# Slice softmax two steps ahead, token sums one step ahead, in the feed-forwards of layers 0 and 1

## What was changed

In step i, the queues now hold, with n = i + 1 and m = i + 2: in the first half the turn of step m's normalised rows, the token sums, slice tokens and turned slice weights of step n; in the second half the logits, maxima, exponentials and normalisations of step m. Before, all of that was step n's, with only the turn of the rows two steps ahead. The two token sums go to banks 1 and 0 in place of 2 and 0. Before the loop both softmaxes, of steps 0 and 1, are computed. The statistics of the layer norm are made three steps ahead. In layer 0, the product with fcD_w goes to a free part of bank 6 in place of bank 7, the product with silu(z) is formed later (`gate`), the gate's projection comes after the decays, and ScalarE takes the copy of x ahead of the gate's tanh. The diff below has the changed helpers, then layer 1's loop on TensorE, ScalarE and VectorE, then layer 0's on GpSimd, TensorE, ScalarE and VectorE; of the loops it shows the lines added and kept, and those removed are in the kernel above.

```diff
@@ -523,7 +523,9 @@
     if n:
-        pe.wait_ge(s["st_ready"], n)
+        pe.wait_ge(s["xnT_ready"], n)
+    if n >= 2:
+        pe.wait_ge(s["st_ready"], n - 1)
...
@@ -587,8 +589,9 @@
     pe.wait_ge(s["sw_ready"], G4 * n + NT * (b + 1))
+    pe.wait_ge(s["exp_done"], G4 * (n + 1) - b)
     for j in range(NT):
-        last = nc.tensor.matmul(PS[:, 2 - 2 * b, :], core.xn_all[:, n % 2, NT * b + j, :], a.sw[:, NT * b + j, :],
+        last = nc.tensor.matmul(PS[:, 1 - b, :], core.xn_all[:, n % 2, NT * b + j, :], a.sw[:, NT * b + j, :],
...
     act.wait_ge(s["tt_psum"], PAIR * n + b + 1)
-    nc.scalar.activation(a.tt[:, b, :], PS[:, 2 - 2 * b, :], ACT.Copy).then_inc(s["tt_ready"], 1)
+    nc.scalar.activation(a.tt[:, b, :], PS[:, 1 - b, :], ACT.Copy).then_inc(s["tt_ready"], 1)
 def slice_tokens_tensor(core, pe, s, a, n):
     half = H8 // 2
+    if n + 1 < STEPS:
+        pe.wait_ge(s["xnT_ready"], n + 2)
     for b in range(PAIR):
...
@@ -796,43 +801,47 @@
...
                 for i in range(STEPS):
+                    n, m = i + 1, i + 2
                     turned(i)
+                    if m < STEPS:
+                        slices_turn_tensor(core, pe, s, m)
                     heads(i)
+                    if n < STEPS:
+                        token_sums_tensor(core, pe, s, a, n, 0)
                     scores(i)
+                    if n < STEPS:
+                        token_sums_tensor(core, pe, s, a, n, 1)
+                        slice_tokens_tensor(core, pe, s, a, n)
+                        turned_weights_tensor(core, pe, s, a, n, 0)
                     turned_attention(i, 0)
                     turned_attention(i, 1)
+                    if n < STEPS:
+                        for t in range(1, G4):
+                            turned_weights_tensor(core, pe, s, a, n, t)
                     attended(i)
+                    if m < STEPS:
+                        logits_tensor(core, pe, s, a, m, 0)
+                        logits_tensor(core, pe, s, a, m, 1)
                     projected_tensor(core, pe, s, a, i, osT, P_BANKS)
+                    if m < STEPS:
+                        logits_tensor(core, pe, s, a, m, 2)
                     returned_tensor(core, pe, s, a, i, OUT_BANK)
+                    if m < STEPS:
+                        logits_tensor(core, pe, s, a, m, 3)
             @block.scalar
...
@@ -854,42 +863,43 @@
...
                 for i in range(STEPS):
+                    n, m = i + 1, i + 2
                     act.wait_ge(s["stT_psum"], i + 1)
...
+                    if m < STEPS:
+                        slices_turn_scalar(core, act, s, m)
                     heads(i)
+                    if n < STEPS:
+                        token_sums_scalar(core, act, s, a, n, 0)
                     attention(i, 0)
                     attention(i, 1)
+                    if n < STEPS:
+                        token_sums_scalar(core, act, s, a, n, 1)
+                        turned_weights_scalar(core, act, s, a, n, 0)
                     act.wait_ge(s["attnT_psum"], 2 * i + 1)
...
+                    if n < STEPS:
+                        for t in range(1, G4):
+                            turned_weights_scalar(core, act, s, a, n, t)
                     act.wait_ge(s["os_psum"], i + 1)
...
+                    if m < STEPS:
+                        exponentials_scalar(core, act, s, a, m, 0)
                     projected_copy(core, act, nc.scalar.copy, s, a, i, 0, P_BANKS)
+                    if m < STEPS:
+                        for t in range(1, G4):
+                            exponentials_scalar(core, act, s, a, m, t)
             @block.vector
...
@@ -916,48 +926,50 @@
...
                 for i in range(STEPS):
+                    n, m = i + 1, i + 2
+                    if m < STEPS:
+                        slices_scale_vector(core, dve, s, m)
                     dve.wait_ge(s["qk_psum"], 2 * (i + 1))
...
+                    if m + 1 < STEPS:
+                        slices_norm_vector(core, dve, s, m + 1)
                     masked(i)
+                    biased_vector(core, dve, s, a, i)
                     attention(i, 0)
                     attention(i, 1)
+                    if n < STEPS:
+                        slice_tokens_vector(core, dve, s, a, n)
                     dve.wait_ge(s["attnT_psum"], 2 * (i + 1))
...
+                    if m < STEPS:
+                        largest_vector(core, dve, s, a, m, 0)
+                        largest_vector(core, dve, s, a, m, 1)
                     projected_copy(core, dve, nc.vector.tensor_copy, s, a, i, 1, P_BANKS)
+                    if m < STEPS:
+                        normalise_vector(core, dve, s, a, m, 0)
+                        largest_vector(core, dve, s, a, m, 2)
+                        normalise_vector(core, dve, s, a, m, 1)
                     returned_vector(core, dve, s, a, i, OUT_BANK)
+                    if m < STEPS:
+                        largest_vector(core, dve, s, a, m, 3)
+                        normalise_vector(core, dve, s, a, m, 2)
+                        normalise_vector(core, dve, s, a, m, 3)
...
@@ -1094,12 +1106,12 @@
                     pool.wait_ge(s["ms_eps"], i + 1)
...
-                slices_norm_pool(core, pool, s, 0)
-                slices_norm_pool(core, pool, s, 1)
+                for n in range(3):
+                    slices_norm_pool(core, pool, s, n)
                 for i in range(STEPS):
+                    if i + 3 < STEPS:
+                        slices_norm_pool(core, pool, s, i + 3)
                     forward_spread(i)
-                    if i + 2 < STEPS:
-                        slices_norm_pool(core, pool, s, i + 2)
...
@@ -1155,14 +1167,14 @@
...
                                                 start=True, stop=True)
                     last.then_inc(s["g_psum"], 1)
-                    pe.wait_ge(s["z_half"], i + 1)
                     for k in range(KK):
-                        last = nc.tensor.matmul(PS[:, 7, 0:H8], xc[:, k, :], fcd[:, k, :],
+                        last = nc.tensor.matmul(PS[:, 6, N:N + H8], xc[:, k, :], fcd[:, k, :],
...
                     last.then_inc(s["fc_psum"], 1)
                 def scanned(i):
                     pe.wait_ge(s["fc_read"], i + 1)
+                    pe.wait_ge(s["z_half"], i + 1)
                     pe.wait_ge(s["m_ready"], 2 * (i + 1))
                     for h in range(H8):
                         for d in range(2):
...
@@ -1185,67 +1197,79 @@
...
                     last.then_inc(s["os_psum"], 1)
+                def first_half(m):
+                    for t in range(G4):
+                        logits_tensor(core, pe, s, a, m, t)
                 slices_turn_tensor(core, pe, s, 0)
+                first_half(0)
+                slices_turn_tensor(core, pe, s, 1)
                 for b in range(PAIR):
                     token_sums_tensor(core, pe, s, a, 0, b)
                 slice_tokens_tensor(core, pe, s, a, 0)
                 for t in range(G4):
                     turned_weights_tensor(core, pe, s, a, 0, t)
+                first_half(1)
                 for i in range(STEPS):
+                    n, m = i + 1, i + 2
                     turned(i)
+                    if m < STEPS:
+                        slices_turn_tensor(core, pe, s, m)
                     steps_in(i)
                     streams_in(i)
+                    if n < STEPS:
+                        token_sums_tensor(core, pe, s, a, n, 0)
+                    decays(i, 0)
+                    if n < STEPS:
+                        token_sums_tensor(core, pe, s, a, n, 1)
+                    decays(i, 1)
+                    if n < STEPS:
+                        slice_tokens_tensor(core, pe, s, a, n)
                     gate_in(i)
                     streams_out(i)
+                    if n < STEPS:
+                        turned_weights_tensor(core, pe, s, a, n, 0)
                     scanned(i)
+                    if n < STEPS:
+                        for t in range(1, G4):
                             turned_weights_tensor(core, pe, s, a, n, t)
+                    if m < STEPS:
+                        logits_tensor(core, pe, s, a, m, 0)
+                        logits_tensor(core, pe, s, a, m, 1)
                     gated_turned(i)
                     mixed_out(i)
+                    if m < STEPS:
+                        logits_tensor(core, pe, s, a, m, 2)
                     projected_tensor(core, pe, s, a, i, osT, P_BANKS)
+                    if m < STEPS:
+                        logits_tensor(core, pe, s, a, m, 3)
                     returned_tensor(core, pe, s, a, i, OUT_BANK)
             @block.scalar
...
+                def decay(i, d):
+                    for j in range(2):
+                        act.wait_ge(s["d_psum"], 4 * i + 2 * d + j + 1)
+                        nc.scalar.activation(E[:, d, 4 * j:4 * j + 4, :].rearrange("p h t -> p (h t)"),
```

(145 more changed lines are left out.)

92 lines of the change are left out of this document (removed).

## What the kernel has to compute

```python
# both (fx, xm: (B, N, 8 heads, 64) by two linear maps of the normalised x)
sw = softmax((xm @ W_slice.T + b_slice) / temp, axis=-1)          # slice weights
st = einsum('bhnc,bhng->bhgc', fx, sw) / (sw.sum(2) + 1e-05)[..., None]   # slice tokens
ot = mix(st)                                                      # over the 64 slices
out = einsum('bhgc,bhng->bhnc', ot, sw) -> (B, N, 512) @ out_w.T + out_b
# layer 1: mix is attention with 8 heads (W_q, W_k, W_v, softmax over slices)
# layer 0: mix is a bidirectional state-space block: st @ in_w.T gives z, xBC, dt;
#   dt = softplus(dt + dt_bias); xBC = silu(causal_conv3(xBC)); x, B, C from xBC
#   y = scan(exp(dt * -exp(A_log)), dt * B * x, C), forward and backward, shifted by one and added
#   y = y + x * repeat(x @ fcD_w.T + D, 64)
#   yg = y * silu(z); yg = yg * rsqrt(mean(yg ** 2) + 1e-05) * norm_w; return yg @ out_w.T
```

## The kernel as it stood

| | |
|---|---|
| three runs | 6423.12 us median (6405.51 to 6426.92) |
| the profiled execution | 6437.63 us, its span 6435.8 us |
| busy in the span | TensorE 4624.3 us (72%), VectorE 3872.6 (60%), ScalarE 1898.3 (29%), GpSimd 726.0 (11%) |
| layer 0 feed-forward, 1000 to 1300 us of the span | TensorE 255.44 of 300 us, VectorE 170.33, ScalarE 102.17; granted TensorE clock 0.87 |
| layer 1 feed-forward, 1912 to 2457 us | TensorE 409.50 of 545 us, VectorE 308.43, ScalarE 253.78; granted TensorE clock 0.87 |

### Its profile

One profiled execution on the slowest core, in us unless ns is written; L12 is line 12 of the kernel. 1 busy time (PEld: TensorE's weight loads), 2 busy tenths in 40 slices (PEclk: granted clock), 3 DMA queues, 4 the chain that ended last, 5 costly groups with the idle time before them and its releaser, 6 DMA issues. The chain is left out here.

```text
span 6435.8 us, 86738 instructions
## 1 busy us (share of the span) xinstructions
PE 4624.3 (72%) x25942; PEld 3503.7 (54%) x25942; DVE 3872.6 (60%) x18520; ACT 1898.3 (29%) x4853; POOL 726.0 (11%) x957
## 2 busy tenths in 40 slices
PE   5777588888767776999888888888886010268585
PEld 4666366566544544888666666656564010146464
DVE  3333455555335554454788878878787999635223
ACT  2333233333224443455222222233232000012132
POOL 0000000000100000000111101100001000027332
PEclk6555688888888887999899999999898555699798
DMA  1000000000000001000000000000000000001355
GB/s 31 0 0 0 29 1 1 1 1 1 2 8 1 1 1 42 1 1 1 1 1 1 1 1 1 1 2 1 1 1 1 0 1 1 2 8 49 116 169 185
DMA packets 84797, 107.19 MB, mean 17 GB/s; under 512 B 13064, under 2 KB 64912, under 8 KB 84368
## 3 DMA queue, kind: packets, MB, share of 16 engines
q1 hardware_dynamic: 75152, 82.89, 4.3%
q0 software_dynamic: 9216, 19.19, 0.8%
HBM read 78.68 MB, written 23.37 MB: 16 GB/s over the span
## 5 line engine op out<-in xcount | busy, mean ns | idle before, releaser
L1945 PE MATMUL PS<-xnT,l2f_w 128*128 128x512 f32 x1024 | 555.7, 669 | 0.0
L1950 PE MATMUL PS<-l2f_w,l2f_hT 128*128 128x128 f32 x4096 | 537.7, 288 | 7.0 <-DVE l2f_acc L2101 7.0
L2019 ACT ACTIVATE l2f_hT<-PS,l2f_b 128x512 f32<-128x512 f32 x512 | 351.0, 686 | 565.2 <-PE PS L1945 544.7
L1950 PEld LDWEIGHTS PS<-l2f_w,l2f_hT 128*128 128x128 f32 x4096 | 498.3, 200 | 7.4 <-issue 7.4
L2900 POOL TENSOR_TENSOR hh_scalars<-hh_scalars,hh_half 128x1 f32<-128x1 f32 x256 | 169.8, 663 | 1457.5 <-DVE hh_scalars L2911 1457.5
L1654 PE MATMUL PS<-l2g_hT,l2g_wih 128*128 128x128 f32 (+3 forms) x1152 | 304.7, 417 | 12.0 <-DVE l2g_hT L1790 12.0
L1945 PEld LDWEIGHTS PS<-xnT,l2f_w 128*128 128x128 f32 x1024 | 191.5, 208 | 139.5 <-issue 139.5
L301 PE MATMUL PS<-l0g_v,l0g_pT 128*128 128x32 f32 x1024 | 223.4, 393 | 47.6 <-issue 35.1
L301 PEld LDWEIGHTS PS<-l0g_v,l0g_pT 128*128 128x128 f32 x1024 | 216.8, 322 | 71.0 <-issue 71.0
L1654 PEld LDWEIGHTS PS<-l2g_hT,l2g_wih 128*128 128x128 f32 x1152 | 220.4, 199 | 62.3 <-DVE l2g_hT L1790 20.1
L1710 ACT ACTIVATE l2g_gates<-PS,l2g_bias 128x128 f32<-128x128 f32 (+3 forms) x576 | 202.0, 423 | 157.7 <-PE PS L1660 120.0
(11 more groups left out here) (682 smaller groups left out, 11270.5 us busy)
## 6 DMA issues: line engine op xcount, KB each, us to landing
l3f_pk<-L_ffn_pack_dram SPq DMA_DIRECT2D x71, 580.0 KB, 3.9
l3f_xs<-routed_rows SPq DMA_DIRECT2D x71, 132.0 KB, 2.2
l3f_yb<-routed_y SPq DMA_DIRECT2D x32, 256.0 KB, 4.3
l2f_w<-L_ffn_W_dram SPq DMA_DIRECT2D x16, 256.0 KB
out_dram<-x_resident SPq DMA_DIRECT2D x16, 256.0 KB, 4.5
l0f_inw<-L_ffn_hy_in_w_T_dram SPq DMA_DIRECT2D x1, 2336.0 KB, 8.8
routed_y<-l3f_y,l3f_slot POOLq DMA_INDIRECT x142, 3.5
routed_rows<-l3f_rows,l3f_at POOLq DMA_INDIRECT x128, 2.3
```

Source lines behind the costliest of these rows:

```text
L1945: nc.tensor.matmul(PS[:, 2 + k, :], w1[:, e, k * PT:(k + 1) * PT], core.xnT[:, :], start=True, stop=True).then_inc(s["h_psum"], 1)
L1950: last = nc.tensor.matmul(PS[:, e_bank(e), t * PT:(t + 1) * PT], hT[:, e % 2, k, t * PT:(t + 1) * PT], w2[:, e, k, :], start=(k == 0), sto ...
L2019: nc.scalar.activation(hT[:, e % 2, k, :], PS[:, 2 + k, :], ACT.Gelu, bias=b1[:, e, k:k + 1]).then_inc(s["gelu_done"], 1)
```

## Expected

No engine was taken as full: chains through TensorE, VectorE and ScalarE set each step, so only waits could be won. Layer 0 +21, layer 1 -7 and ends +14 gave +28 us: 6451 us, between 6380 and 6515 us.

## Timing with the edit

Change in run time: +0.98%.

The changed kernel takes 6485.36 us (6480.39 to 6490.34) against 6425.02 us (the three runs of before and one more): ratio 1.0098, 95% interval 1.0072 to 1.0123, some 60 us slower. The spans of the profiled executions differ by 52.8 us (6488.6 - 6435.8), and the two stages went opposite ways.

The account below looks back on a forecast made before the run.

Parts of the forecast that it names:

- The steps of layer 0: Layer 0's loop: reordering leaves about +1.5 us a step, over 14 steps some +21 us.
- the steps of layer 1: Layer 1's loop: a 3.26 us wait ahead of the second token sums goes, new waits come; -0.5 us a step, -7 us.
- the ends of the two stages: Each stage computes two softmaxes before its loop and saves one near its end; about +7 us a stage, +14 us.
- a gated product 3 us earlier: Layer 0: walking the new order through gives the gated product about 3 us earlier in a step.
- a square 4 us late: Layer 0, ScalarE: the square stands behind logits, a maximum and exponentials of the step after next; about 4 us of delay.
- copies of the projection 2 us late: Layer 0: the projection's copies stand behind another group of exponentials; about 2 us of delay.
- a turn of the next rows 2.5 us late: Layer 0, step's start: the turn waits for the last normalisation and the scaling, about 2.5 us, though the state is ready.
- What overlaps leaves about +1.5 us a step: Layer 0: after overlap, the earlier gated product and the delays leave about +1.5 us a step, some +21 us over 14.
- the strongest way to the other side: Token sums and slice tokens keep TensorE's clock higher: 2.5 us a step, 30 steps -75 us, about 6365 us; faster 0.31.
- the heads' new wait of some 5 us: Layer 1: heads wait some 5 us behind the last softmax tile, scaling and turn; TensorE idles, lower clock probably returns elsewhere.

## Review

### Why the prediction was right, and where it was not

The forecast was 6451 us, 28 us more than the 6423 us known then; measured were 6485 us, 60 us (0.98%) more than 6425 us. Direction and range held, but as the balance of terms that were all mis-sized. The steps of layer 0 were put at +21 us, and its loop lost 72.0; the steps of layer 1 were put at -7 us, and its loop won 60.1; the ends of the two stages were put at +14 us and cost 33.1. That errors of +51, -53 and +19 us left the total within the range is luck. With the changed layer 1 kept and layer 0 alone put back to its old order the kernel took 6372.6 us, 0.65% less than the kernel before (6413.9 us beside it), so the whole loss is layer 0's. Savings against the changed kernel are given below as differences of ratios to the kernel before, which was timed again beside each run.

**Main cause.** Two pieces of work for the step after next were put into in-order queues ahead of pieces on layer 0's own chain, and TensorE fell to its lower clock in the idle time. On ScalarE the square of the gated product, from which the root mean square is made, stood behind a group of exponentials and started 5.0 us after its operand was there (0.0 before). On TensorE the input projections stood behind the turn of rows that VectorE had yet to scale, after a last softmax tile, and started 4.8 in place of 1.9 us after the step before had returned. Moving the square and the copy behind it ahead of the exponentials took off 45 us, moving the turn behind the projections 72 us, and both together 117 us: layer 0's step went to 54.2 us, from 62.2, and 57.4 before the change. The step of the new order is thus shorter than the old one; two places cost more than it saves. That the stage gains as a whole is not shown: its start stays 16 us longer, and the kernel with both moves (ratio 0.9915 to the kernel before) and the one with layer 0's old order (0.9935) do not differ clearly.

**In layer 0 the single delays were about right; what was taken off for overlap was not.** The prediction listed a gated product 3 us earlier, a square 4 us late, copies of the projection 2 us late and a turn of the next rows 2.5 us late. That adds up to +5.5 us a step; "What overlaps leaves about +1.5 us a step" took 4 us off, and this failed: the 13 full steps grew by 5.8 us on average. Counted from the start of the projections, the gated product came 2.9 us earlier; the scaling behind it came 3.9 us later after it, the copies cost 0.9 us, and the projections started 2.9 us later: together +4.8; a slower output mix adds 2.0, and a shorter way from the scaling to the mix takes 1.0 off. These are links of one chain and not parallel ways, as the two moves show, whose gains add up (45 + 72 = 117 us). What the prediction did not price in layer 0 is TensorE's clock: on average the input projections took 8.0 in place of 5.7 us, the scan products 7.1 in place of 5.8, the output mix 5.8 in place of 3.8, together 5.5 us a step. At the old speeds the gated product would have come some 6.5 us earlier, by an estimate from these means (2.9 + 2.3 + 1.3), so that the 3 us came out near by two errors. The granted clock of the loop was 0.80 against 0.86: more of it at the 1.2 GHz level, less at 2.4.

**The clock is a cause of its own size.** With the changed order kept and two idle gaps of 4.2 and 3.8 us filled with matmuls whose results nobody reads, the clock was 0.96, the scan took 3.76 us, the mix 3.84, and the kernel 106 us less (6373.5 us, ratio 0.9932 in place of 1.0098). The Trainium skill, page "TensorE: Matmul & The Clock Gate", section "HAM oscillation — how this bites in real kernels", describes a loop whose waits let the clock fall each round, so that the work behind each wait starts slow. This trace agrees with it: the scan took 7.06 us behind 4.17 us of idle time and 3.76 us behind a filled gap. The 106 and the 117 us can't be added up into shares: moving the two pieces also ended gaps, and part of what the fill returns (the scan took 5.8 us on average before the change too) was no part of the loss. Both remedies at once were not tried.

**Layer 1: the strongest way to the other side came true there.** The prediction named as that way that the token sums and slice tokens, without their late waits, keep TensorE at its higher clock and win about 2.5 us a step. For layer 1 it expected instead that the heads' new wait of some 5 us would bring the lower clock back ahead of the slice tokens, and put the step at -0.5 us. The wait was right in size (the return to the heads 6.3 us in place of 2.0), but the clock mostly stayed: the wait ahead of the slice tokens was 1.95 us, the token sums ran at 1.88 and 1.98 us in place of 3.78 and 3.42, the loop's clock rose from 0.85 to 0.89, and the step fell by 4.0 us. This reading is from the two traces; no run took layer 1's change apart.

**The ends** (each stage now computes two softmaxes ahead of its loop) were put at +7 us a stage: up to the first return layer 0 took 20.7 us more and layer 1 12.4. The prediction set against it what the last steps save, which the loops' 72.0 and 60.1 us already hold.

### What to carry to other kernels

When work of a later step is moved into an earlier one, go through each in-order queue and ask of every moved piece what it stands ahead of: a piece with slack must follow the pieces on the step's own chain, or its own late operand is paid by the chain. Take nothing off for overlap between delays that are links of one chain: here two of them cost 45 and 72 us, and 117 us together. Then list TensorE's gaps in the new order, since work moved out of a gap can leave the matmuls behind that gap slow: here the scan went from 5.8 to 7.1 us on average when the token sums and slice tokens around it went elsewhere, and to 3.76 us when the gap ahead of it was filled.

### What the runs showed of the hardware

Idle time of only 2.32 us on TensorE, with a short turn on either side (0.60 and 1.00 us), stood before slow projections in all 13 full steps (7.3 to 8.4 us; 5.71 with the second turn moved behind them). The gap just ahead does not decide alone: with the one ahead of the turn of the normalised product cut from 3.82 to 1.18 us, the output mix behind it ran at 5.4 to 5.5 us in 11 of 13 steps, and in 4 of 13 when the projections' wait was gone too (3.84 in the others). Filling two gaps a step was enough to bring the granted clock from 0.80 to 0.96. A filling matmul of 128 by 128 in float32 shows as two records and takes 0.23 us (7.31 us for 32), so 32 of them overran a gap of 4.2 us by 3.0 us.
